# Second attention of an AdaLN mixture-of-experts kernel: x updated in PSUM, turned exponentials copied in halves, next scores behind the first value product

**Profile.** One profiled execution on the slowest core, in us unless ns is written; L12 is line 12 of the kernel. 1 busy time (PEld: TensorE's weight loads), 2 busy tenths in 40 slices (PEclk: granted clock), 3 DMA queues, 4 the chain that ended last, 5 costly groups with the idle time before them and its releaser, 6 DMA issues.

```text
span 427.7 us, 7766 instructions
## 1 busy us (share of the span) xinstructions
PE 306.6 (72%) x2485; PEld 219.9 (51%) x2485; DVE 299.6 (70%) x1294; ACT 176.5 (41%) x382; POOL 207.6 (49%) x325
## 2 busy tenths in 40 slices
PE   3878771149999999429787887786401299999866
PEld 2667651025576776314565566564300156787754
DVE  2589768787966535487678988878488799793224
ACT  2567622330334555631476666655113302433402
POOL 3346446002767777553746664432340016677760
PEclk9999965558999999958999999999655589999989
DMA  5276679770112555677910010650100001111137
GB/s 157 73 274 248 221 263 323 231 186 11 49 49 55 168 158 172 187 216 228 389 49 2 26 28 28 195 152 27 50 1 1 0 8 38 32 42 44 41 114 219
DMA packets 42142, 50.83 MB, mean 119 GB/s; under 512 B 3907, under 2 KB 26006, under 8 KB 42102
## 3 DMA queue, kind: packets, MB, share of 16 engines
q1 hardware_dynamic: 38518, 43.61, 32.6%
q0 software_dynamic: 3584, 6.73, 5.3%
HBM read 29.89 MB, written 20.43 MB: 118 GB/s over the span
## 4 chain that ended last, share of the span: by engine, by line
DVE 33%; PE 21%; POOL 20%; issue 16%; DMA 7%; ACT 2%; SPq 1%; POOLq 0%; DVEq 0%
POOL arena L656 8%; POOL y_rows L672 5%; PE psum L957 5%; DVE junk L1537 4%; DVE row_max L1745 4%; POOL y_rank L672 4%; DVE prob L1754 3%; PE psum L1128 3%; PE psum L1171 3%; PE psum L1111 2%; DVE z L1351 2%; DVE arena L1619 2%; PE psum L1055 2%; POOL rstd L496 2%; DMA mod_b<-mod_rows 2%
## 5 line engine op out<-in xcount | busy, mean ns | idle before, releaser
L656 POOL DMA_INDIRECT arena<-h_rows,row_idx x56 | 54.9, 981 | 79.4 <-DVE row_idx L1638 64.2
L818 ACT ACTIVATE arena<-psum,vec_cols 128x512 f32<-128x512 f32 (+1 forms) x64 | 38.1, 602 | 54.1 <-PE psum L1111 53.4
L1128 PE MATMUL psum<-w,arena 128*128 128x128 f32 (+1 forms) x448 | 54.8, 278 | 2.8 <-ACT arena L818 2.8
L1171 PE MATMUL psum<-w_att,ident 128*128 128x384 f32 x110 | 46.5, 575 | 12.9 <-POOL gate_r L695 12.5
L1128 PEld LDWEIGHTS psum<-w,arena 128*128 128x128 f32 (+1 forms) x448 | 50.7, 182 | 6.7 <-issue 5.5
L496 POOL TENSOR_TENSOR rstd<-var_eps,minus_half 128x2 f32<-128x2 f32 x32 | 22.7, 710 | 57.6 <-DVE var_eps L1343 57.4
L1111 PE MATMUL psum<-xgT,w 128*128 128x512 f32 (+1 forms) x128 | 47.6, 514 | 1.3 <-ACT xgT L810 0.8
L1619 DVE TENSOR_SCALAR arena<-iota_t,lo 128x128 bf16<-128x128 bf16 x256 | 43.8, 272 | 0.1
L1171 PEld LDWEIGHTS psum<-w_att,ident 128*128 128x128 f32 x110 | 24.0, 228 | 28.5 <-POOL gate_r L695 12.7
L672 POOL DMA_INDIRECT y_rows<-o_e,row_idx x32 | 31.2, 975 | 13.0 <-issue 9.1
L1066 PE MATMUL psum<-count,same 128*128 128x3 bf16 x30 | 5.6, 187 | 39.6 <-DVE junk L1537 39.6
(11 more groups left out here) (265 smaller groups left out, 706.3 us busy)
## 6 DMA issues: line engine op xcount, KB each, us to landing
y_rows<-zeros SPq DMA_DIRECT2D x8, 1024.0 KB, 4.7
mod_b<-mod_rows SPq DMA_DIRECT2D x2, 1536.0 KB, 11.0
h_rows<-h SPq DMA_DIRECT2D x24, 128.0 KB, 1.9
w<-in_L_ffn_W SPq DMA_DIRECT2D x1, 2048.0 KB, 11.1
w<-in_L_ffn_W SPq DMA_DIRECT2D x2, 1024.0 KB, 6.5
y_rank<-zeros SPq DMA_DIRECT2D x2, 1024.0 KB, 11.5
h_rows<-zeros SPq DMA_DIRECT2D x2, 1024.0 KB, 13.3
x<-in_L_attn_x SPq DMA_DIRECT2D x4, 256.0 KB, 4.5
```

Source lines behind the costliest of these rows:

```text
L656: g.indirect_dma_start(out=xg[0:m, e % LOOK, j, :], out_offset=None, in_=h_dram[l], in_offset=bass.IndirectOffsetOnAxis(ap=row_idx[0:m, e, ...
L818: g.activation(hid[:, (e + 1) % 2, c, 0:w], hid_bank[(FC * u + c) % 3][:, 0:w], fn, bias=vec_cols[:, k:k + 1]).then_inc(s_hid_ready, 1)
L1128: ins = g.matmul(o, hid[:, e % 2, c, j * P:j * P + m], w2[l][:, e, c, :], start=(c == 0), stop=(c == FC - 1))
L1171: g.matmul(spare_bank[:, 0:3 * D], ident[:], w_att[:].rearrange("p k d -> p (k d)"), start=True, stop=True)
```

**Old kernel.**

| what | value |
|---|---|
| time, median of 3 runs | 430.59 us (430.04 to 430.75) |
| the profiled execution: its own time, and its span | 429.41 us, 427.7 us |
| busy over the span | PE 72%, DVE 70%, PEld 51%, POOL 49%, ACT 41% |
| starts of the row maxima of batches 0 to 7 (L1745) | 207.52, 217.47, 228.12, 239.12, 250.66, 262.34, 273.86, 284.92 us |
| VectorE's choice of the two best experts of the first half (L1503 to L1515) | 297.24 to 299.92 us |
| start of the transpose that opens the search of layer 2 | 314.89 us |
| busy in the stretch 264.0 to 275.5 us (one step) | PE 9.24, PEld 7.09, DVE 10.07, ACT 7.63, POOL 5.42 us |
| granted TensorE clock | 1.00 in that stretch, 0.61 from 298 to 315 us |

**Computes.**

```python
h = layernorm(x) * (1 + ca) + sa                      # per batch
q, k, v = split(h @ W_qkv.T + b_qkv)                  # 16 heads of 8 features
# attention inside blocks of 64 tokens
attn = softmax(einsum('bhnld,bhnmd->bhnlm', q * 8**-0.5, k))
out = einsum('bhnlm,bhnmd->bhnld', attn, v)
x = x + ga * (out @ W_out.T + b_out)
h = layernorm(x) * (1 + cb) + sb
probs = softmax(h @ Wr + br)                          # 8 experts
gates, ids = top_k(probs, 2)                          # then an expert takes 308 (token, choice) pairs at most
# experts: silu(h[tok] @ W1 + b1) @ W2 + b2, times the gate, added to x with gb
```

**Modification.** The gate of the residual is multiplied into the output projection's weight (w_gated on GpSimd), and TensorE makes the whole new x in bank 7: the projection, the gated bias as a product of one row with ones, and x itself through the identity. ScalarE copies the result to x, which VectorE did with a multiply and an add. VectorE's statistics of the new x move to the head of the next step (for the last two batches they stay). The eight transposes of a tile's exponentials signal after four and after eight, and ScalarE copies each bank by itself. The scores of batch st-1 are sent in step st right behind the first value product of batch st-2, where they were sent at the head of step st+1. In the last steps the turned h, the logits and the pieces of the top-2 choice are put elsewhere. Left out below are the semaphores' names and the unchanged rest of the top-2 choice.

```diff
@@ -137,6 +137,7 @@
         row_sum = sb("row_sum", [P, 2, TB])
         inv_sum = sb("inv_sum", [P, 2, HEADS])
         att = sb("att", [P, 2, TB, D])
+        w_ga = sb("w_ga", [D, 2, D])
         z2 = sb("z2", [P, 2, TB, D])
         h2 = sb("h2", [P, 2, TB, D])
         h2T = sb("h2T", [D, 2, T])
...
@@ -635,12 +636,13 @@
                 g.tensor_tensor(batch_tiles(x, b), batch_tiles(x, b), batch_tiles(y_last, b), ALU.add
                                 ).then_inc(s_xe_ready, 1)
-            def x_bias(b):
-
-                pool.wait_ge(s_z_ready, B + b + 1)
+            def w_gated(b):
+
+                pool.wait_ge(s_wT_ready, 1)
                 pool.wait_ge(s_bg_ready, 1)
-                g.tensor_tensor(batch_tiles(x, b), batch_tiles(x, b),
-                                bo_ga[:, b:b + 1, :].to_broadcast([P, TB, D]), ALU.add).then_inc(s_xb_ready, 1)
+                if b >= 2:
+                    pool.wait_ge(s_pr_done, TB * (b - 1))
+                g.tensor_tensor(w_ga[:, b % 2, :], w_outT[:], mod_b[1][:, b, GA, :], ALU.mult).then_inc(s_wg_ready, 1)
             def gather(l, e):
...
@@ -698,16 +700,18 @@
                     x_experts(st + 1)
                 if st < FIRST:
                     pow_(2 * B + st)
+                if 0 <= st - 4 < B - 2:
+                    pow_(3 * B + st - 4)
                 if 0 <= st - 1 < B:
                     km_(st - 1)
                 if 0 <= st - 4 < B:
                     h2_(1, st - 4)
                 if FIRST <= st < B:
                     pow_(2 * B + st)
-                if 0 <= st - 3 < B:
+                if B - 2 <= st - 3 < B:
                     pow_(3 * B + st - 3)
-                if 0 <= st < B:
-                    x_bias(st)
+                if 0 <= st - 2 < B:
+                    w_gated(st - 2)
             gate_parts(1)
             for st in range(E + 5):
                 if 0 <= st - 5 < E:
...
@@ -885,10 +889,12 @@
                              ).then_inc(s_lp_ready, 1)
             def lt_(u):
-                act.wait_ge(s_lt_done, u + 1)
                 if u >= 2:
                     act.wait_ge(s_lpv_done, u - 1)
-                g.copy(probT[:, u % 2, :], turn_banks(u)).then_inc(s_lt_ready, 1)
+                for k in range(2):
+                    act.wait_ge(s_lt_done, 2 * u + k + 1)
+                    g.copy(probT[:, u % 2, 512 * k:512 * (k + 1)], turn_banks(u)[:, 512 * k:512 * (k + 1)]
+                           ).then_inc(s_lt_ready, 1)
             def lraw_(u):
...
@@ -904,13 +910,18 @@
                     act.wait_ge(s_pr_done, u - 1)
                 g.copy(oT[:, u % 2, :], bank[7][:, 0:P]).then_inc(s_lo_ready, 1)
+            def x_local(u):
+
+                act.wait_ge(s_pr_done, u + 1)
+                g.copy(x[:, u, :], bank[7][:, 0:P]).then_inc(s_xl_ready, 1)
+
             def gate_exp(k):
                 c = slice(k * NT // 2, (k + 1) * NT // 2)
                 act.wait_ge(s_ex_in, k + 1)
                 g.activation(ex[:, c, :], lg[:, c, :], ACT.Exp).then_inc(s_ex_ready, 1)
-            for st in range(B + 6):
+            for st in range(B + 3):
                 if st == B + 2:
                     gate_exp(0)
                 if 0 <= st - 3 < B:
...
@@ -921,20 +932,29 @@
                     lraw_(TB * (st - 3) + 1)
                 if 0 <= st - 1 < B:
                     lqk_(st - 1)
+                if 0 <= st - 3 < B:
+                    x_local(TB * (st - 3))
                 if 0 <= st - 2 < B:
                     lexp_(TB * (st - 2))
                     lexp_(TB * (st - 2) + 1)
-                if 0 <= st - 5 < B:
+                if 0 <= st - 5 < B - 3:
                     h2T_(B + st - 5)
                 if 0 <= st - 2 < B:
                     lt_(TB * (st - 2))
                 if 0 <= st - 3 < B:
                     lo_(TB * (st - 3) + 1)
+                if st == B + 2:
+                    h2T_(2 * B - 2)
                 if 0 <= st - 2 < B:
                     lt_(TB * (st - 2) + 1)
                     lraw_(TB * (st - 2))
+                if 0 <= st - 3 < B:
+                    x_local(TB * (st - 3) + 1)
+                if st == B + 1:
+                    h2T_(2 * B - 3)
                 if 0 <= st - 1 < B:
                     vg_(st - 1)
+            h2T_(2 * B - 1)
             gate_exp(1)
             signs(1)
             g.activation(table_in[:, 3:4], table_in[:, 1:2], ACT.Silu)
...
@@ -1209,7 +1229,7 @@
                 pe.wait_ge(s_km_ready, b + 1)
                 if b >= 1:
-                    pe.wait_ge(s_lt_ready, TB * b)
+                    pe.wait_ge(s_lt_ready, 2 * TB * b)
                 for n in range(NB):
                     t, h = n // 2, n % 2
                     for i in range(HG):
...
@@ -1222,13 +1242,15 @@
             def lt(u):
                 pe.wait_ge(s_lm_ready, TB * (u // TB + 1))
                 pe.wait_ge(s_lp_ready, u + 1)
-                transposes(turn_banks(u), [prob[:, u % 2, c * P:(c + 1) * P] for c in range(HP)]
-                           ).then_inc(s_lt_done, 1)
+                for k in range(2):
+                    transposes(turn_banks(u)[:, 512 * k:512 * (k + 1)],
+                               [prob[:, u % 2, c * P:(c + 1) * P] for c in range(HP // 2 * k, HP // 2 * (k + 1))]
+                               ).then_inc(s_lt_done, 1)
             def lpv(u):
                 b, t = u // TB, u % TB
                 pe.wait_ge(s_vg_ready, b + 1)
-                pe.wait_ge(s_lt_ready, u + 1)
+                pe.wait_ge(s_lt_ready, 2 * (u + 1))
                 if u >= 1:
                     pe.wait_ge(s_ln_ready, u)
                 for h in range(2):
...
@@ -1246,19 +1268,24 @@
             def lo(u):
                 pe.wait_ge(s_ln_ready, u + 1)
                 if u >= 1:
-                    pe.wait_ge(s_ap_ready, u)
+                    pe.wait_ge(s_xl_ready, u)
                 transposes(bank[7][:, 0:P], [o_blk[:, u % 2, :]]).then_inc(s_lo_done, 1)
             def proj(u):
+                b = u // TB
+                pe.wait_ge(s_wg_ready, b + 1)
                 pe.wait_ge(s_lo_ready, u + 1)
-                g.matmul(bank[7][:, 0:P], oT[:, u % 2, :], w_outT[:], start=True, stop=True
-                         ).then_inc(s_pr_done, 1)
-
-            for st in range(B + 6):
-                if 0 <= st - 2 < B:
-                    lscores(st - 2)
+                g.matmul(bank[7][:, 0:P], oT[:, u % 2, :], w_ga[:, b % 2, :], start=True, stop=False)
+                g.matmul(bank[7][:, 0:P], ones[0:1, :], bo_ga[0:1, b, :], start=False, stop=False)
+                g.matmul(bank[7][:, 0:P], ident[:], x[:, u, :], start=False, stop=True).then_inc(s_pr_done, 1)
+
+            for st in range(B + 4):
+                if st == 2:
+                    lscores(0)
                 if 0 <= st - 3 < B:
                     lo(TB * (st - 3))
+                if st == B + 2:
+                    logits(1, B - 3)
                 if 0 <= st - 1 < B:
                     tz(B + st - 1)
                     if st < 3:
...
@@ -1284,17 +1311,27 @@
                     lt(TB * (st - 2))
                 if 0 <= st - 3 < B:
                     lo(TB * (st - 3) + 1)
+                if st == B + 2:
+                    t2(1, B - 2)
                 if 0 <= st - 2 < B:
                     lt(TB * (st - 2) + 1)
                     lpv(TB * (st - 2))
-                if 0 <= st - 5 < B:
+                if 0 <= st - 1 < B and st >= 2:
+                    lscores(st - 1)
+                if 0 <= st - 5 < B - 3:
                     logits(1, st - 5)
                 if 0 <= st - 3 < B:
                     proj(TB * (st - 3) + 1)
+                if st == B + 1:
+                    t2(1, B - 3)
+                if st == B + 2:
+                    logits(1, B - 2)
                 if st - 1 == B:
                     keep_warm(2, bank[1])
                 if 0 <= st - 2 < B:
                     lback(TB * (st - 2))
+            t2(1, B - 1)
+            logits(1, B - 1)
             search(1)
             experts(1)
...
@@ -1484,21 +1521,22 @@
                 link(g.tensor_reduce(r, c, AX_X, ALU.max))
                 g.tensor_tensor(c, c, r.unsqueeze(2).to_broadcast([P, i1 - i0, E]), ALU.subtract).then_inc(s_ex_in, 1)
+            def top2_probs(i0, i1):
+
+                r, exs = tok_r[:, i0:i1], ex[:, i0:i1, :]
+                dve.wait_ge(s_ex_ready, 2 if i0 == 0 else 3)
+                link(g.tensor_reduce(r, exs, AX_X, ALU.add))
+                link(g.reciprocal(r, r))
+                link(g.tensor_tensor(exs, exs, r.unsqueeze(2).to_broadcast([P, i1 - i0, E]), ALU.mult))
+                for i in range(i0, i1):
+                    ins = g.max(top8[:, i, :], ex[:, i, :])
+                link(ins)
+
             def values_top2(i0, i1):
-
-                def per_token(t):
-                    return t.unsqueeze(2).to_broadcast([P, i1 - i0, E])
                 def eq(t, c):
```

(53 more changed lines are left out.)

**Predicted.** The prediction took a loop through three engines in the second attention to set the time. Six longer steps cost 12.3 us, less 1.1 in the first step and 4.4 at the end: +6.8, about 437.0 us, range 426 to 442.

**Effect.** Run time went up by 5.9%.

The kernel after takes 458.33 us (median of 5, 451.96 to 459.83), the kernel before 430.59 us (median of 5, 429.14 to 432.96): 27.7 us more, 1.064 times the time by the medians. Two of the five executions after, 459.62 and 459.83 us, lie over 1.5% above the quickest and are left out of the ratio of the mean times, which is 1.059, with a 95% interval of 1.054 to 1.065. The profiled execution is the quickest of the five: 451.96 us, span 450.2 us, 22.5 us more than the span before.

What follows compares the result with a forecast made beforehand.

Steps and rivals of the forecast that it cites:

- 5.5 us of gains: Second attention: 1.1 us gained in its first step and 4.4 us at the end, both subtracted from the slowdown.
- The step of the loop goes from 11.5 to 13.7 us: Second attention, row maximum to row maximum: longer head and tail make a step 13.7 us, 2.2 more.
- The early steps: Second attention, the two steps that have no logits yet: about 1.8 us longer each.
- Six steps: Second attention loop: two early steps at about 1.8 us and four at 2.2 us more, 12.3 us together.
- The two added products: Head of the step: two further products behind the projection, in front of the keys, about 0.27 us each.
- the turned copies: Head of the step: exponentials and turned copies end 9.4 us after the row maximum, about 0.9 us later than before.
- The first step gains 1.1 us: First step of the second attention: about 1.1 us shorter, as its scores wait only for a half copy.
- The end gains 4.4 us: End of the second attention: 2.7 us and 2.7 us leave the chain, added products give back about 1.
- One round of transpose, copy and logits: End of the second attention: this round leaves the chain, a gain of 2.7 us.
- The first top-2 choice: End of the second attention: this choice moves into a wait, a gain of 2.7 us.
- The other side: Earlier scores and lighter VectorE hold the step at 11.5 us or just below: about 425 us; chance of faster 0.26.

**Why the direction was right and the size wrong.**

The forecast was 437.0 us, with 426 to 442 as the range; measured were 458.33 us. The slowdown was foreseen at +6.4 us (the terms of the sum add up to +6.8) and came out at +27.7.

The main cause is the new place of the scores on TensorE. With that one edit taken back, the changed kernel took 435.36 us instead of 458.33; with that one edit alone, the old kernel took 444.80 us instead of 431.45. It costs in two ways: each step gets longer, and TensorE then sits at its lower clock for part of the loop. Filling its idle time with unused products brought the changed kernel to 443.76 us. The place of the scores does not act alone: with the scores left in the new place and only the statistics of the new x moved from the head of the step to behind the subtractions of the row maxima, the changed kernel took 442.53 us. The two gains, 23.0 and 15.8 us, add up to more than the 27.7 lost, so they overlap; part of both is the lower clock.

Two steps of the prediction failed. Its sum had no term for TensorE's clock (14.6 us), and it counted 5.5 us of gains, in the first step and at the end, that did not come. The longer steps of the loop were foreseen. With the clock held the slowdown is 12.3 us, close to the forecast 6.8 and these 5.5 together, and 443.76 us is still above the range.

- *The step of the loop goes from 11.5 to 13.7 us, because the scores (1.12 us) stand in front of the logits, the projection, the copy of x, its statistics and the next row maximum.* Right: 13.56 us in every step of this kind at the full clock. The early steps, forecast at 1.8 us more each, took 12.70 us where they took 10.65 and 11.00. Six steps were to cost 12.3 us; with the clock held at 1.00 they cost 12.2.
- *The two added products take 0.27 us each, and the turned copies end 9.4 us after the row maximum.* Both a little off, and against each other: each product stands on the chain with 0.41 us, and the copies ended 8.9 us after the row maximum. The exponentials began 4.3 us after it, 0.7 us later than before.
- *TensorE's clock.* This is the larger of the two steps that failed: the sum had no term for it. It priced every product as in the loop before, where the granted clock was 1.00. In the changed loop TensorE waited 1.64 us around the start of each row maximum from the second on, where it had waited up to 1.39 us before; in two steps of the profiled execution the clock then fell to the level of 1.2 GHz for some 7 us, the keys' products took 1.91 us for 1.03, and the steps 16.1 and 15.6 us. The Trainium skill, in "TensorE: Matmul & The Clock Gate", "What's actually happening", says that the array has two clocks, 1.2 and 2.4 GHz, and that activity releases the higher one. The trace agrees as far as it goes, with stretches at 1.00 and one of 7.8 us at 0.56, and the runs bear it out: with 1.46 us of unused products in that wait no step fell. But the length of the wait does not settle it: with those statistics moved behind the subtractions the wait was 0.68 us, shorter than in the old kernel, and the clock fell in two steps all the same. What tips it in these loops stays open. The loss is 8.8 us between the profiled spans of 450.2 and 441.4 us and 14.6 us between the medians; the other timed executions of the changed kernel had mean clocks of 0.828 to 0.836, the profiled one 0.851.
- *The first step gains 1.1 us, as its scores wait only for a half copy.* Missed: 9.88 us after 9.95. The scores did start 0.9 us earlier in it, but the turned-back values and their normalisation, which used to be done ahead of the row maximum, now ran behind the scores.
- *The end gains 4.4 us.* Missed: it took 32.0 us for 29.97, and 29.93 with TensorE's wait in the loop filled by unused products, so with the loop's clock held it gained nothing either. One round of transpose, copy and logits was to leave the chain for 2.7 us, but in the old kernel it had mostly overlapped the last statistics: from the start of these to the last logits on VectorE it took 6.3 us before and 5.8 with that wait filled. The first top-2 choice, 2.7 us, was to vanish in a wait; it was still running when the last logits came, as the end of the chain of waits of that same run shows:

```profile
319.42 0.60 DVE z L1392 x2
...
322.64 0.24 DVE tmp_a L1555
...
323.16 0.27 DVE val L1557
323.43 0.06 DVE lg L1470
```

  The last logits' products ended at 322.5 us on TensorE, and VectorE came to them only behind the last piece of that choice. Ahead of that, the normalisation of the last tile began 14.8 us after the last row maximum in that run and 14.9 us after it in the old one. The time that the top-2 choice no longer took there went to a longer step: its turned-back values ran on TensorE 11.0 us after the row maximum, where they ran at 9.9.
- *The other side: the earlier scores and the lighter VectorE hold the step at 11.5 us or below.* Nothing of that was seen. Even with the scores in their old place the step is 11.9 us at 10.51 us of TensorE work: what left VectorE came back on TensorE and ScalarE, and the kernel was 1.0% slower than before, 3.9 us. In the profiled executions its six steps together took 2.5 us more than before, and its first step and the end 1.0 us less. Which part of the 3.9 us the added products and the half copies have was not separated.

Two items of the 22.5 us of span are not laid to the change. The first row maximum came 1.5 us later, but in the four trial kernels too, at 209.0 to 209.6 us, among them the one that differs from the old kernel only behind that point. The part behind the search varied between 112.8 and 115.1 us over the six kernels without an edit there.

**What to carry to other kernels.**

On an engine that takes its work in order, sending something "as soon as its input is there" puts it in front of all that follows: ask whose chain the next instructions are on. The scores were needed only once the statistics were done, and of the two places tried the better one was behind the products that start that chain. And when a change lengthens the steps of a loop on TensorE or moves its waits, give the forecast a rival with stretches at the lower clock, priced by the durations seen there (here 1.91 us for 1.03), even where the old loop kept its full clock. Filling a wait with products that are thrown away tests this, and here it brought 14.6 us back.

**What the runs showed of the hardware.**

The same step with the same wait ran at either clock: in the profiled execution of the changed kernel TensorE was idle for 1.64 us around the start of six row maxima, and the clock fell behind three of them (244, 261 and 303 us) and not behind the other three. Nor does the longest wait of a step order the kernels. The old one waited up to 1.39 us in its steps and kept 1.00 in all of them. The one with the statistics moved behind the subtractions waited 0.68 us ahead of falls at 256 and 283 us, although TensorE was busy for a larger share of its steps at the full clock (10.58 of 12.60 us, against 9.27 of 11.52 in the old one). Filling the wait held the clock in all six steps of the profiled execution, and the mean clock of its four whole executions was 0.868 to 0.877, against 0.828 to 0.851 without. So one profile can be kinder than the median: 451.96 against 458.33 us here. With the clock held, four executions lay within 0.4% (443.11 to 444.80 us); without, five lay within 1.7% (451.96 to 459.83 us).
